# Differential attention on one core: six products of parts in two halves of the array's rows, and part of the head norm on POOL

### Which function is being tuned?

```python
h = layernorm(x) * (1 + ca) + sa                     # x: (4, 512, 256); sa, ca, ... from silu(c) @ wmod
q = (h @ Wq.T).reshape(b, t, 32, 8).transpose(0, 2, 1, 3)   # 32 maps of head size 8
k = (h @ Wk.T).reshape(b, t, 16, 8).transpose(0, 2, 1, 3)   # repeated 2x
v = (h @ Wv.T).reshape(b, t, 8, 16).transpose(0, 2, 1, 3)   # repeated 2x
probs = softmax(q * 8 ** -0.5 @ k.T + causal_mask)
aw = probs[:, :, 0] - lam * probs[:, :, 1]           # pairs of maps
attn = aw @ v
attn = attn * rsqrt(mean(attn * attn) + 1e-5) * g * (1 - LAMBDA_INIT)   # head norm
x = x + ga * (attn @ Wo.T)
h = layernorm(x) * (1 + cb) + sb
x = x + gb * moe(h)   # a shared expert and the top 2 of 8, each silu(h @ w1.T) * (h @ w3.T) @ w2.T
```

### What does the change do?

- Of the nine products of parts six are kept (the pairs in `PAIRS`), so that a map needs 48 rows and 3 for the maximum. The maps of the first key head lie in rows 0 to 50, those of the second in rows 64 to 114; `row_scores` and `scores` address one half each.
- `row_scores` gives the two halves in turn, each with its own bank; the mask is still added by a product of 128 rows, and the order of the maps in `scores` is 0, 2, 1, 3.
- The parts are stored in DRAM once for each product they take part in: 18 stores per batch (9 before), and four loads per group (2 before); the maximum is sent in two pieces.
- The difference of the pair, its square and the multiply-add ahead of the root move from VectorE to POOL; VectorE keeps the sum of squares, which now stands behind the fourth reduction of a later turn.
- The logits of the first batch wait for the last heads where formerly the whole tail did.

```diff
@@ -23,8 +23,14 @@
 NPART = 3
-QKROWS = NPART * NPART * D
+
+PAIRS = [(0, 1), (0, 0), (0, 2), (1, 0), (1, 1), (2, 0)]
+Q_AT = {i: [n for n, p in enumerate(PAIRS) if p[0] == i] for i in range(NPART)}
+K_AT = {j: [n for n, p in enumerate(PAIRS) if p[1] == j] for j in range(NPART)}
+QKROWS = len(PAIRS) * D
 QKMROWS = QKROWS + NPART
+HALF = P // 2
+ORDER = [0, 2, 1, 3]
 NEXP = 8
@@ -41,7 +47,8 @@
 RW = 2 * E + TOPK
-NSTORE = 3 * NPART
+NSTORE = 3 * len(PAIRS)
+NLOAD = 4
 UNROLL = 4
@@ -69,8 +76,8 @@
 
-    q_parts = nc.dram_tensor("q_parts", (GROUPS, D, NPART, GM, T), bf16).ap()
-    k_parts = nc.dram_tensor("k_parts", (GROUPS, NPART, D, 2, T), bf16).ap()
+    q_parts = nc.dram_tensor("q_parts", (GROUPS, QKROWS, GM, T), bf16).ap()
+    k_parts = nc.dram_tensor("k_parts", (GROUPS, QKROWS, 2, T), bf16).ap()
     mod_rows = nc.dram_tensor("mod_rows", (B, 4 * E), f32).ap()
@@ -205,7 +212,7 @@
         mx_rest = sb("mx_rest", [P, NB, GM], f32, during)
-        mx_part = sb("mx_part", [P, NB, NPART, GM], bf16, during)
+        mx_part = sb("mx_part", [P, NB, 2, NPART, 2], bf16, during)
         rsum = sb("rsum", [P, NB, 2, 2], f32, during)
@@ -219,8 +226,8 @@
         v_all = sb("v_all", [P, GROUPS, NB, 32], f32, early)
-        q_x = [sb(f"q_x{u}", [QKMROWS, GM, T], bf16, early) for u in range(UNROLL)]
-        k_x = [sb(f"k_x{u}", [QKMROWS, 2, T], bf16, early) for u in range(UNROLL)]
+        q_x = [sb(f"q_x{u}", [P, 2, T], bf16, early) for u in range(UNROLL)]
+        k_x = [sb(f"k_x{u}", [P, T], bf16, early) for u in range(UNROLL)]
         probs = [sb("probs0", [P, 10, T], f32, early)]
@@ -244,7 +251,7 @@
         var1, rstd1, var2, rstd2 = sem("var1"), sem("rstd1"), sem("var2"), sem("rstd2")
-        square, rooted = sem("square"), sem("rooted")
+        square, differed, summed = sem("square"), sem("differed"), sem("summed")
         part1, rest1, part2, part3, v_kept = (sem(n) for n in ("part1", "rest1", "part2", "part3", "v_kept"))
@@ -344,23 +351,26 @@
                 for t in range(2):
+                    rows = q_parts[b * KVH + 4 * t:b * KVH + 4 * t + 4].rearrange("g r c t -> g r (c t)")
                     for i in range(NPART):
-                        sp.dma_start(q_parts[b * KVH + 4 * t:b * KVH + 4 * t + 4, :, i].rearrange("g d c t -> g d (c t)"),
-                                     qk_part[b % 2][:, t, i, :]).then_inc(stored[b], 16)
+                        for n in Q_AT[i]:
+                            sp.dma_start(rows[:, n * D:(n + 1) * D], qk_part[b % 2][:, t, i, :]).then_inc(stored[b], 16)
+                rows = k_parts[b * KVH:(b + 1) * KVH].rearrange("g r c t -> g r (c t)")
                 for j in range(NPART):
-                    sp.dma_start(k_parts[b * KVH:(b + 1) * KVH, j].rearrange("g d c t -> g d (c t)"),
-                                 qk_part[b % 2][:, 2, j, :]).then_inc(stored[b], 16)
+                    for n in K_AT[j]:
+                        sp.dma_start(rows[:, n * D:(n + 1) * D], qk_part[b % 2][:, 2, j, :]).then_inc(stored[b], 16)
 
...
 
-                sp.dma_start(q_x[u][0:QKROWS], q_parts[ds(g, 1)].rearrange("g d i c t -> (g d i) (c t)")
-                             .unsqueeze(0).broadcast_to([NPART, D * NPART, GM * T])).then_inc(qk_in[u], 16)
-                sp.dma_start(k_x[u][0:QKROWS], k_parts[ds(g, 1)].rearrange("g j d c t -> (g j d) (c t)")
-                             .unsqueeze(1).broadcast_to([NPART * D, NPART, 2 * T])).then_inc(qk_in[u], 16)
+                for h in range(2):
+                    sp.dma_start(q_x[u][h * HALF:h * HALF + QKROWS], q_parts[g, :, 2 * h:2 * h + 2]).then_inc(qk_in[u], 16)
+                    sp.dma_start(k_x[u][h * HALF:h * HALF + QKROWS], k_parts[g, :, h]).then_inc(qk_in[u], 16)
 
...
                 sp.wait_ge(max_copied, g + 1)
-                sp.dma_start(q_x[u][QKROWS:QKMROWS], max_T[par][:, :]).then_inc(max_in[u], 16)
+                for h in range(2):
+                    sp.dma_start(q_x[u][h * HALF + QKROWS:h * HALF + QKMROWS], max_T[par][h * NPART * 2:(h + 1) * NPART * 2]
+                                 ).then_inc(max_in[u], 16)
 
@@ -472,7 +482,7 @@
             for u in range(UNROLL):
-                pool.memset(k_x[u][:, :, :], 1.0).then_inc(kones_set, 1)
+                pool.memset(k_x[u][:, :], 1.0).then_inc(kones_set, 1)
             own.link(pool.memset(v_all[:, :, :, :], 0.0))
@@ -502,34 +512,41 @@
 
+            def square_heads(g):
+
+                w = o_w[:, :, :, :, :].rearrange("p n h s e -> p (n h) s e")
+                pool.wait_ge(heads_read, g + 1)
+                if g:
+                    pool.wait_ge(normed, g)
+                pool.tensor_tensor(o_d[:, :, :, :].rearrange("p n h e -> p (n h) e"), w[:, :, 0, :], w[:, :, 1, :], ALU.add
+                                   ).then_inc(differed, 1)
+                pool.wait_ge(differed, g + 1)
+                pool.tensor_tensor(o_sq[:, :, :, :], o_d[:, :, :, :], o_d[:, :, :, :], ALU.mult).then_inc(square, 1)
+
             def scale_heads(g):
-
-                pool.wait_ge(square, g + 1)
-                pool.tensor_tensor(o_ss[:, :, :], o_ss[:, :, :], minus_half[:, :, 0:2], ALU.pow).then_inc(rooted, 1)
-                pool.wait_ge(rooted, g + 1)
+                pool.wait_ge(summed, g + 1)
+                own.link(pool.tensor_scalar(o_ss[:, :, :], o_ss[:, :, :], 1.0 / VD, EPS, ALU.mult, ALU.add))
+                own.link(pool.tensor_tensor(o_ss[:, :, :], o_ss[:, :, :], minus_half[:, :, 0:2], ALU.pow))
                 pool.tensor_tensor(attn[:, :, ds(g * 2 * VD, 2 * VD)].rearrange("p n (h e) -> p n h e", e=VD),
...
 
-
-            for u in range(UNROLL):
-                if u >= 2:
-                    scale_heads(u - 2)
-                cut_future(u, u)
-            def turn(n, u):
-                scale_heads(n * UNROLL + (u - 2))
-                cut_future(n * UNROLL + u, u)
-
-            for n in range(1, GROUPS // UNROLL - 1):
-                for u in range(UNROLL):
-                    turn(n, u)
-            for u in range(UNROLL):
-                turn(GROUPS // UNROLL - 1, u)
-                if u == 2:
+            def turn(g, u):
+                if g >= 2:
+                    square_heads(g - 2)
+                cut_future(g, u)
+                if g >= 2:
+                    scale_heads(g - 2)
+
+            for g in range(GROUPS):
+                turn(g, g % UNROLL)
+                if g == GROUPS - 2:
                     gate_weights(0)
                     gate_weights(1)
+            square_heads(GROUPS - 2)
             scale_heads(GROUPS - 2)
             root(0, var2, rstd2)
+            square_heads(GROUPS - 1)
             scale_heads(GROUPS - 1)
@@ -663,7 +680,7 @@
                     before_u = (u - 1) % UNROLL
-                    free = None if start else 16 * (n if u == 0 else n + 1)
+                    free = None if start else 32 * (n if u == 0 else n + 1)
                     keep_max(g + 1, (u + 1) % 2, before_u, free)
@@ -843,14 +860,15 @@
                 n = 0 if k == 0 else 1 if k == 1 else 2 + (k - 2) // 2
-                maps = range(GM) if k < 2 else range(2 * (k % 2), 2 * (k % 2) + 2)
-                each = (1, 2, 1, 1)[n] if n else 4
+                each = 2 if k < 2 else 1
                 cols = (n + 1) * P
-                for m, c in enumerate(maps):
-                    o = ps[:, pair(k) + m // each, (m % each) * cols:(m % each + 1) * cols]
-                    mm(o, q_x[u][0:QKROWS, c, n * P:(n + 1) * P], k_x[u][0:QKROWS, c // 2, 0:cols],
-                       m % each == 0, False)
-                for h in range(len(maps) // each):
+                for m in range(each):
+                    c = m if k < 2 else k % 2
+                    for h in range(2):
+                        mm(ps[:, pair(k) + h, m * cols:(m + 1) * cols],
+                           q_x[u][h * HALF:h * HALF + QKROWS, c, n * P:(n + 1) * P],
+                           k_x[u][h * HALF:h * HALF + QKROWS, 0:cols], m == 0, False)
+                for h in range(2):
                     o = ps[:, pair(k) + h, 0:each * cols].rearrange("p (m s) -> p m s", m=each)[:, :, n * P:cols]
@@ -861,23 +879,24 @@
                     last = pe.transpose(o[0:NPART * GM, n * P:(n + 1) * P],
-                                        mx_part[:, n, :, :].rearrange("p i c -> p (i c)"), ident_b[:, :])
+                                        mx_part[:, n, :, :, :].rearrange("p h i c -> p (h i c)"), ident_b[:, :])
                 last.then_inc(max_t, 1)
...
                 o = bank(ring(f"S{k}"))
+                h = ORDER[k % 4] // 2 if k < 8 else k - 8
+                mine = slice(h * HALF, h * HALF + QKMROWS)
+                q, keys = q_x[u][mine], k_x[u][mine]
                 if k < 4:
-                    last = mm(o, k_x[u][:, k // 2, 0:P], q_x[u][:, k, :], True, True)
+                    last = mm(o, keys[:, 0:P], q[:, ORDER[k] % 2, :], True, True)
                 elif k < 8:
-                    c = k - 4
```

(75 more changed lines are left out.)

### What does the profiler show before the change?

How to read it: one execution, slowest core, us unless ns; L and a number is a source line. 1 busy time by engine, 2 the same in 40 slices (tenths; PEclk the granted TensorE clock), 3 DMA queues, 4 the chain that set the end, 5 groups by cost and what they waited for, 6 DMA issues and landing times.

```text
span 710.6 us, 11839 instructions
## 1 busy us (share of the span) xinstructions
PE 625.3 (88%) x4125; PEld 386.0 (54%) x4125; DVE 435.6 (61%) x995; ACT 320.5 (45%) x590; POOL 270.7 (38%) x421
## 2 busy tenths in 40 slices
PE   2793767999999999999999876498999999999992
PEld 2451332544545544454454466376777677777772
DVE  5552852889898888888887668637222232223326
ACT  0351033777777777777777511132222232223230
POOL 5200010555555555555555630011334444444422
PEclk9997655999999999999999988599999999999997
DMA  9034281111111111111110069920112222223229
GB/s 299 13 115 160 79 235 43 53 53 51 51 52 45 50 45 50 51 53 52 53 53 2 2 152 269 216 39 9 44 54 94 89 92 89 92 89 104 86 72 303
DMA packets 56410, 63.13 MB, mean 89 GB/s; under 512 B 15316, under 2 KB 47452, under 8 KB 56353
## 3 DMA queue, kind: packets, MB, share of 16 engines
q1 hardware_dynamic: 47840, 43.43, 21.6%
q0 software_dynamic: 4992, 14.47, 6.6%
q10 hardware_dynamic: 3520, 4.49, 1.8%
HBM read 46.73 MB, written 16.15 MB: 88 GB/s over the span
## 4 chain that ended last, share of the span: by engine, by line
PE 71%; DVE 15%; DMA 6%; SPq 4%; issue 2%; ACT 1%; POOL 1%; DVEq 0%; ACTq 0%; POOLq 0%
PE ps L839 48%; PE ps L890 11%; DVE mx L1241 5%; PE ps L1068 2%; PE ps L896 2%; PE ps L1046 2%; DMA k_parts<-qk_part 1%; PE ps L863 1%; DVE xn L1160 1%; DMA gb_bc<-mod_rows 1%; SPq L348 1%; DVE bst L1136 1%; DMA q_x<-max_T 1%; DVE xn L1152 1%; DVE xn L1156 1%
## 5 line engine op out<-in xcount | busy, mean ns | idle before, releaser
L637 ACT ACTIVATE probs<-ps 128x512 f32<-128x512 f32 x320 | 185.8, 595 | 88.4 <-PE ps L839 79.0
L1241 DVE TENSOR_REDUCE mx<-ps 128x4 f32<-128x512 f32 (+2 forms) x192 | 192.1, 1041 | 44.4 <-PE ps L839 44.4
L839 PE MATMUL ps<-q_x,k_x 75*128 75x384 bf16 (+3 forms) x512 | 120.0, 309 | 11.3 <-DMA q_x<-max_T 10.4
L839 PE MATMUL ps<-k_x,q_x 72*128 72x384 bf16 (+3 forms) x512 | 107.2, 313 | 3.4 <-DVE mx L1241 1.2
L839 PE MATMUL ps<-w_all,hT 128*128 x312 | 96.2, 450 | 0.0
L890 PE MATMUL ps<-probs,v_all 128*32 128x512 f32 (+3 forms) x1024 | 90.1, 449 | 0.0
L508 POOL TENSOR_TENSOR o_ss<-o_ss,minus_half 128x8 f32<-128x8 f32 x32 | 52.5, 1641 | 79.8 <-DVE o_ss L1279 79.8
L502 POOL TENSOR_SCALAR_AFFINE_SELECT probs<-probs 128x512 f32<-128x512 f32 x128 | 78.7, 625 | 0.0
L724 ACT ACTIVATE sil<-ps 128x341 f32<-128x341 f32 x55 | 25.1, 457 | 105.3 <-PE ps L839 105.3
L559 POOL DMA_INDIRECT y_rows<-y_sb,to_row x39 | 39.0, 1001 | 82.3 <-DVE y_sb L1448 82.3
L839 PEld LDWEIGHTS ps<-q_x,k_x 75*128 75x128 bf16 x512 | 39.8, 99 | 54.0 <-ACT probs L637 32.5
(11 more groups left out here) (167 smaller groups left out, 794.0 us busy)
## 6 DMA issues: line engine op xcount, KB each, us to landing
q_x<-q_parts SPq DMA_DIRECT2D x32, 288.0 KB
k_x<-k_parts SPq DMA_DIRECT2D x32, 144.0 KB
y_in<-y_rows SPq DMA_DIRECT2D x8, 512.0 KB, 7.4
w_all<-wff_in SPq DMA_DIRECT2D x13, 256.0 KB
q_parts<-qk_part SPq DMA_DIRECT2D x24, 128.0 KB
w_all<-wff_in SPq DMA_DIRECT2D x8, 336.0 KB
x_sb<-x_in SPq DMA_DIRECT2D x4, 512.0 KB, 7.2
h_rows<-gb_bc SPq DMA_DIRECT2D x4, 512.0 KB, 6.3
```

Source lines behind the costliest of these rows:

```text
L637: act.activation(probs[par][:, k, :], bank(ring(f"S{k}")), ACT.Exp).then_inc(exp_done, 1)
L839: return pe.matmul(o, lhsT, rhs, start=start, stop=stop, skip_group_check=True)
L1241: return dve.tensor_reduce(mx[:, n, c], src, AX.X, ALU.max).then_inc(max_done, 1)
```

### What were the times without the change?

| | |
|---|---|
| time, median of 3 (lowest, highest) | 710.96 us (710.88, 712.38) |
| profiled execution, its time and its span | 712.41 us, 710.6 us |
| busy in the span: PE, PEld, DVE, ACT, POOL | 625.3, 386.0, 435.6, 320.5, 270.7 us |
| 120 to 370 us of the span (the loop): PE, DVE, ACT, POOL busy of 250 us | 248.2, 221.3, 186.8, 129.8 us |
| granted TensorE clock in that stretch | 1.00 |
| shares of the chain that ended last | PE 71%, DVE 15%, DMA 6%, SyncE's queue 4% |

### What was predicted before the run?

TensorE was taken to bound the steady stretch at 9.2 us per group of four maps. From 711 us, 3 us saved over 31 groups and 26 us added at the start gave 734 us, range 697 to 750 (8 chances in 10).

### Faster or slower?

The kernel now needs 7.0% more time.

The kernel after the change takes 760.85 us (median of 6, 756.93 to 763.27), the kernel before 710.92 us in the same comparison: ratio 1.0703, 95% interval 1.0671 to 1.0736. It is slower by 50 us.

A forecast was written before the change was run, and what follows sets the result against it.

The forecast's parts named there:

- savings and changes: In the loop, per group: at most 1.5 us saved, some 13 partition changes add 1.3 us; about 9.1 us left, gain 0.1.
- a term ahead of the loop: Ahead of the loop: more store and load issues 15 to 18 us, doubled bytes, last stores and loads 8 to 11; 26 in all.
- a lighter VectorE: In the loop: VectorE, relieved of about 0.8 us per group, no longer stalls TensorE, saving 0.25 us per group.
- The strongest way to the other side: In the loop: half/whole row changes cost nothing, groups fall to 8.0 us, kernel takes 698 us; chance of faster 0.34.

### Why was the prediction wrong?

The forecast was 734 us, 697 to 750; the kernel takes 760.85 us. The direction was right, and in the loop savings and changes did balance; the size missed, by a term ahead of the loop.

**Main cause.** Of the 50 us, 36 come from where the stores of the parts go in DRAM. With only the axes of the two DRAM tensors reordered, so that the rows of a query store are pieces of 4 KB (2 KB for keys) with a stride, the changed kernel took 724.79 us instead of 760.85. As changed, a query store's target is one run of 32 KB in each of 4 groups; while such stores run, a quarter of the engines' time is busy at 96 GB/s, for key stores with 8 groups about a half at some 175 GB/s, and with the reordered axes the share was 0.56 to 0.62 at 183 to 206 GB/s. The queue of SyncE backs up: it takes 0.53 us per query store at first and 1.28 us later, against 0.60 throughout with the reordered axes, and the program sends the first maxima only when the last store has landed.
**The step that failed.** The forecast priced the start at 26 us: 9 + 6 + 9 more DMA issues at 0.60 us, the time of a store of the kernel before, gave 15 to 18, and 8 to 11 were put on the doubled bytes, the last stores and the loads. The loop began 41 us later. The price per issue was wrong: 0.60 us belonged to a query store that went through 16 engines and kept the queue free, and the new target, which leaves 4, was not looked at. The count was wrong too, in the other direction: with issues of 0.60 us the loop began only 6.4 us later than before. Twice the stores then fit largely into stretches in which the queue had stood idle (in the kernel before it waits until 72.9 us for the last batch and until 83.8 us for the first maxima), and the loads, whose source is no longer repeated three times over, take 0.42 us of the queue instead of some 0.77, so that twelve of them took 5.5 us where six had taken 4.8.

**The halves and the changes of partition.** The forecast said that running two halves of the rows side by side, with a lighter VectorE, saves at most 1.5 us per turn and that some 13 changes between half and whole rows take 1.3 us of it back at 0.1 us each, so that a turn stays at 9.1 us. It measured 9.23 (9.24 before). Both sides of that balance were shown apart: with row products of 48 instead of 72 rows in the kernel before, which adds changes and saves nothing, a turn took 10.14 us and the kernel 739.29 instead of 711.38 us; with the mask in halves, which removes 11 changes from the changed kernel, a turn took 8.44 us and the kernel 736.11 us. The gap at a change is seen directly: the mask of whole rows starts 0.32 us behind a pair of half-row products, a mask of half rows 0.23 us. The Trainium skill, "TensorEngine Tiling (Array Packing)", section "Tiling Modes", says: "Changing tiling mode (not just tile) drains the TensorE"; the trace agrees, at about 0.1 us for each change.

**The strongest way to the other side.** The forecast's rival had changes that cost nothing, a turn of 8.0 us and 698 us for the kernel. The same two runs refute it.

**VectorE.** The forecast expected a lighter VectorE to remove 0.25 us of stall per turn. It does not: with the head norm's move alone in the kernel before, the wait for the fourth reduction stayed at 5.2 us in 15 turns, the turn grew from 9.24 to 9.34 us, and the kernel took 715.73 us, 4.4 more. That wait is the 0.97 us of one reduction behind its own product, while TensorE has too little other work to fill it; VectorE stood idle for 0.38 us ahead of that reduction in both kernels. The new sum of squares ahead of the last two reductions delays the scaling for which the third scores product waits. Behind the loop, the path through POOL is longer: from the last transpose of heads to the last store of the normed rows it took 45.2 us instead of 42.2. In the changed kernel that stretch took 44.2 us; the wait for the scaling is absent in its loop, whose chain is TensorE's own work throughout.

**What stays open.** The profiled executions differ by 44.6 us (755.2 against 710.6). Of these the layout is 34.8 and the remaining delay of the start 6.4, the loop takes 0.3 less and what follows it 3.7 more. Of the 3.7, 2 us lie in the stretch with the longer path through POOL; the rest has no cause shown, and with the reordered axes, with the same instructions there, what follows the loop took 2.7 us longer still (309.6 instead of 306.9). The other 5 us of the 50 belong to executions that were not profiled; which stage they lie in is not known.

### What carries over to other kernels?

When a layout in DRAM changes, read the target of each store anew: a run that grows longer can leave the transfer fewer outer rows to be divided among the engines, here 4 instead of 32, and a queue that issues in order hands that delay to all behind it. Running two products side by side in halves of the array pays only where the products between them use the same partition; count the changes and price them, here 0.1 us each, before counting the columns saved. A wait for an operation just behind its producer is a latency, and taking other work off that engine does not shorten it; where the remaining work stands in its order can even lengthen it.

### What did the runs show that was not expected?

- A contraction of 48 or 51 rows behaved as half of the array by itself and changed the partition, where 72 and 75 rows did not: fewer rows made the kernel before 27.9 us slower.
- The issue of a load that repeated its source took 0.77 us of SyncE's queue, that of a plain one 0.42 us.
- Query stores in pieces of 4 KB with a stride were faster than in runs of 32 KB: 183 to 206 GB/s against 96 GB/s, with the same bytes. The short pieces went through 16 engines and the long runs through 4.
